# Relational rounds in four chunks, ten one-hot tiles, tile exchanges once a round, and all engine loops written out

## The edit

In the relational passes the ten steps of a round are four chunks of 3, 2, 3 and 2 steps. The products of a chunk lie side by side in one PSUM bank, TensorE signals once a chunk, and VectorE then does the chunk's sums one after the other and makes the one-hots ten steps ahead (five before), in ten tiles. Slots of gathered rows go back when the step has been summed (before: multiplied). All of TensorE's tile work of a round (mean, products, next stage) stands after the fourth step, with one signal for ten transposes, and the stages of one tile are spread over up to six rounds (four before), so seven `LATE` rounds follow instead of five. `dst_all` is gone; keys are made in place and one round later. In all three passes every engine's hardware loop is a Python loop, so the instructions of all iterations stand in the program one after the other.

```diff
-QLOOK = 5
+QLOOK = 10
 ALOOK = 10
-BANKS = 4
...
-LATE = 5
+CHUNKS = ((0, 3), (3, 2), (5, 3), (8, 2))
+PEEL = 8
+MID = 4.5
+WHOLE = 12582912.0
+LATE = 7
...
-        def bank(c, k):
-            return (UN * (c % 2) + k) % BANKS
+        def chunk_at(k):
+            b, = [b for b, (k0, n) in enumerate(CHUNKS) if k0 <= k < k0 + n]
+            return b, CHUNKS[b][0], CHUNKS[b][1]
...
-            for c in range(2):
-                body(0, c, first, True)
-            with eng.Fori(1, 23) as j:
+            for j in range(2):
                 for c in range(2):
                     body(j, c, first, True)
-            with eng.Fori(0, (READ_AT - 46) // 2) as j:
-                for c in range(46, 48):
+            for j in range(2, 23):
+                for c in range(2):
+                    body(j, c, first, True)
+            for c in range(2):
+                body(23, c, False, False, relations=first)
+            for j in range(0, (READ_AT - 48) // 2):
+                for c in range(48, 50):
                     body(j, c, False, False)
-            for c in range(READ_AT, READ_AT + 6):
+            for c in range(READ_AT, READ_AT + PEEL):
                 body(0, c, False, False)
-            with eng.Fori(0, (QROUNDS - READ_AT - 6) // 2) as j:
-                for c in range(READ_AT + 6, READ_AT + 8):
+            for j in range(0, (QROUNDS - READ_AT - PEEL) // 2):
+                for c in range(READ_AT + PEEL, READ_AT + PEEL + 2):
                     body(j, c, False, False)
 
...
-                pg = [psum(st, f"{name}_pg{k}", [P, 512])[0:KW, 0:W1] for k in range(BANKS)]
-                pr = psum(st, f"{name}_pr", [P, 512])
-                pT = [psum(st, f"{name}_pt{k}", [P, 512]) for k in range(2)]
-                po = pT[1][0:TN, 0:D]
+                bank = [psum(st, f"{name}_pg{k}", [P, 512]) for k in range(4)]
+                pg = [bank[b][0:KW, m * W:m * W + W1] for b, (_, n) in enumerate(CHUNKS) for m in range(n)]
+                pr = bank[1][:, 2 * W:2 * W + TN]
+                po = bank[1][0:TN, 2 * W + TN:2 * W + TN + D]
+                pT = [psum(st, f"{name}_pt{k}", [P, 512]) for k in range(3)]
+                spare = pT[2][0:TN, 512 - 2 * W:512]
...
-                        with pool.Fori(0, GROUPS // QSLOTS) as i:
+                        for i in range(0, GROUPS // QSLOTS):
...
-                            gate(act, "act", (s_pe, count_q(upto)))
+                            gate(act, "act", (s_acc, count_q(upto)))
...
-                                if here:
-                                    read(n, odd, later, k, offsets[k])
-                                if chunk and k == 6 and not (isinstance(j, int) and j + 3 >= CT):
+                                if here and k >= UN // 2:
+                                    for m in range(2 * k - UN, 2 * k - UN + 2):
+                                        read(n, odd, later, m, offsets[m])
...
+                        def scaled(j, c):
+
                             n, odd, half, here, later = tile_at(j, c, 1)
+                            if not here:
+                                return
                             S3 = S[odd][:, :].rearrange("p (r f) -> p r f", f=W1)
-                            if here and k == 2:
-                                gate(dve, "dve", (s_sr[odd], 16 * WT * half + 16 * WT))
-                                v.tensor_scalar(inv[:, :], S3[:, :, D], 1.0, None, ALU.max).then_inc(s_c, 1)
-                            if here and k == 3:
-                                dve.wait_ge(s_c, 2 * n + 1)
-                                v.reciprocal(ratio, inv[:, :]).then_inc(s_c, 1)
-                            if here and k == 4:
-                                dve.wait_ge(s_c, 2 * n + 2)
-                                v.tensor_tensor(S3[:, :, 0:D], S3[:, :, 0:D],
-                                                ratio.rearrange("p (r a) -> p r a", a=1).to_broadcast([TN, NREL, D]),
-                                                ALU.mult).then_inc(s_scl, 1)
-                            if here and k in (8, 9):
-                                copied(n, k - 8)
+                            gate(dve, "dve", (s_sr[odd], 16 * WT * half + 16 * WT))
+                            v.tensor_scalar(inv[:, :], S3[:, :, D], 1.0, None, ALU.max).then_inc(s_c, 1)
+                            dve.wait_ge(s_c, 2 * n + 1)
+                            v.reciprocal(ratio, inv[:, :]).then_inc(s_c, 1)
+                            dve.wait_ge(s_c, 2 * n + 2)
+                            v.tensor_tensor(S3[:, :, 0:D], S3[:, :, 0:D],
+                                            ratio.rearrange("p (r a) -> p r a", a=1).to_broadcast([TN, NREL, D]),
+                                            ALU.mult).then_inc(s_scl, 1)
...
+                        def products(j, c):
+
                             n, odd, half, here, later = tile_at(j, c, 2)
-                            if here and k == 0:
-                                copied(n, 2)
-                            if here and k == 4:
+                            if here:
+                                dve.wait_ge(s_t, n + 1)
+                                if not isinstance(n, int) or n >= 1:
+                                    dve.wait_ge(s_m, n)
+                                for m in range(3):
+                                    width = 4 * TN if m < 2 else 2 * TN
+                                    last = v.tensor_copy(St[:, m * 4 * TN:m * 4 * TN + width], pT[m][:, 0:width])
+                                last.then_inc(s_cpy, 1)
+                            n, odd, half, here, later = tile_at(j, c, 3)
+                            if here:
                                 dve.wait_ge(s_m, n + 1)
                                 to = A_all[0:TN, ds(n * D, D)]
                                 v.tensor_tensor(to, to, po, ALU.add).then_inc(s_add, 1)
...
+                            for b, (k0, n) in enumerate(CHUNKS):
                                 if steps_on:
-                                    s, b = UN * i + k, k % QLOOK
-                                    dve.wait_ge(s_pe, s + 1)
-                                    if not (peel and k == 0):
-                                        dve.wait_ge(s_acc, s)
-                                    if not peel:
-                                        gate(dve, "dve", (s_st[k], 16 * i))
-                                    v.scalar_tensor_tensor(acc[k][:, :], acc[(k - 1) % ALOOK][:, :], cont[0:KW, ds(s, 1)], pg[bank(c, k)],
-                                                           ALU.mult, ALU.add).then_inc(s_acc, 1)
-                                    match(s + QLOOK, b, count(groups[k]))
-                                if chunk and 1 <= k <= 5:
-                                    rels.part(dve, j, c, k - 1)
-                                if chunk and c == 1 and k == 9:
-                                    rels.key(dve, j, j + 2)
-                                mean(j, c, k)
-                                then.dve(dve, j, c, k)
-                        v.tensor_copy(colsp, cols[:, 0:KW]).then_inc(s_set, 1)
+                                    dve.wait_ge(s_pe, len(CHUNKS) * i + (b + 1))
+                                    for k in range(k0, k0 + n):
+                                        s = UN * i + k
+                                        if not (peel and k == 0):
+                                            dve.wait_ge(s_acc, s)
+                                        if not peel:
+                                            gate(dve, "dve", (s_st[k], 16 * i))
+                                        v.scalar_tensor_tensor(acc[k][:, :], acc[(k - 1) % ALOOK][:, :], cont[0:KW, ds(s, 1)], pg[k],
+                                                               ALU.mult, ALU.add).then_inc(s_acc, 1)
+                                if b == 1:
+                                    if (chunk or relations) and c == 0 and not (isinstance(j, int) and j == 0):
+                                        rels.key(dve, j - 1, j + 1)
+                                    products(j, c)
+                                    then.products(dve, j, c)
+                                if steps_on:
+                                    for k in range(k0, k0 + n):
+                                        match(UN * i + k + QLOOK, k, count(groups[k]))
+                                if chunk:
+                                    for step in ((0,), (1,), (2, 3), (4,))[b]:
+                                        rels.part(dve, j, c, step)
+                                if b == 0:
+                                    scaled(j, c)
+                                then.dve(dve, j, c, b)
...
+                        def mean(j, c):
+
+                            n, odd, half, here, later = tile_at(j, c, 3)
+                            if here:
                                 if isinstance(n, int) and n == 0:
```

(171 more changed lines are left out.)

87 lines of the change are left out of this document (33 added, 54 removed).

## The program it belongs to

```python
h = maximum(layernorm(x), 0)
edge_type = argmax(edge_attr_42[:, 16:-16], axis=1)                 # 10 relations
def rgcn(h, w_rel, root, bias):                                     # run twice
    seg  = dst * 10 + edge_type
    sums = segment_sum(h[src], seg); cnt = segment_sum(1, seg)
    mean = (sums / maximum(cnt, 1)).reshape(N, 10, 128)
    return einsum('nrd,rdo->no', mean, w_rel) + h @ root + bias
x = x + rgcn(relu(rgcn(h, w_rel1, root1, b1)), w_rel2, root2, b2)
h = maximum(layernorm(x), 0)
xl, xr = h @ W_l, h @ W_r                                           # 4 heads of 32
score  = einsum('ehc,hc->eh', leaky_relu(xr[dst] + xl[src], 0.2), att)
alpha  = segment_softmax(score, dst)
x = x + segment_sum(alpha * xl[src], dst) + bias
```

## Baseline

| | us |
|---|---|
| median of 3 runs | 12438.5 |
| profiled execution | 12437.77 (span 12435.9) |
| GpSimd busy | 9005.2 (72%) |
| TensorE matmul busy | 9026.0 (73%) |
| TensorE weight load busy | 8225.9 (66%) |
| VectorE busy | 7863.1 (63%) |
| ScalarE busy | 2068.7 (17%) |
| first gather of pass 1 starts at | 340.44 |
| first gather of pass 2 starts at | 4330.02 |
| first gather of attention starts at | 8327.72 |
| last gather of attention starts at | 12267.63 |

### One profiled run, no edit

How to read it: one execution, slowest core, us unless ns; L and a number is a source line. 1 busy time by engine, 2 the same in 40 slices (tenths; PEclk the granted TensorE clock), 3 DMA queues, 4 the chain that set the end, 5 groups by cost and what they waited for, 6 DMA issues and landing times. The chain is left out here.

```text
span 12435.9 us, 279497 instructions
## 1 busy us (share of the span) xinstructions
PE 9026.0 (73%) x59599; PEld 8225.9 (66%) x59600; DVE 7863.1 (63%) x17429; ACT 2068.7 (17%) x5956; POOL 9005.2 (72%) x9486
## 2 busy tenths in 40 slices
PE   5566667777777766666777777766777777777777
PEld 4565667777777766666777777765666666666666
DVE  2555546666666655554777777764767666666777
ACT  2000000000000000000000000014444444444442
POOL 0677777777777577777777777757777777777776
PEclk6787888888889888888888888888998888898988
DMA  4666545555555444444555555557888888888887
GB/s 70 133 137 136 111 80 112 112 112 113 112 111 114 97 81 81 80 81 86 114 114 115 116 115 114 114 112 191 238 233 236 236 236 235 235 237 232 236 238 207
DMA packets 1433475, 1823.01 MB, mean 147 GB/s; under 512 B 379591, under 2 KB 998431, under 8 KB 1426692
## 3 DMA queue, kind: packets, MB, share of 16 engines
q0 software_dynamic: 300000, 634.20, 28.0%
q1 hardware_dynamic: 910830, 881.77, 26.8%
q10 hardware_dynamic: 222113, 300.75, 7.8%
HBM read 1355.30 MB, written 458.67 MB: 146 GB/s over the span
## 5 line engine op out<-in xcount | busy, mean ns | idle before, releaser
L700 POOL DMA_INDIRECT p_g<-htab,p_i x6250 | 5924.1, 948 | 1976.9 <-issue 1894.0
L919 PE MATMUL p_pg<-p_g,p_oh 128*120 x33600 | 4853.6, 310 | 1752.5 <-ACTq L726 1174.3
L919 PEld LDWEIGHTS p_pg<-p_g,p_oh 128*120 128x120 f32 x33600 | 4615.6, 215 | 1948.9 <-issue 1931.8
L1293 POOL DMA_INDIRECT a_g<-xlw,a_i x3125 | 2988.0, 956 | 1040.2 <-issue 878.5
L797 DVE SCALAR_TENSOR_TENSOR p_oh<-key,qbase,p_cols 128x600 f32<-128x600 f32 x3370 | 2816.1, 836 | 13.5 <-issue 2.9
L853 DVE SCALAR_TENSOR_TENSOR p_acc<-p_acc,cont,p_pg 120x129 f32<-120x129 f32 x3360 | 1169.0, 348 | 2416.6 <-PE p_pg L919 2097.8
L717 ACT ACTIVATE p_i<-src_i 128x5 int32 (+1 forms) x1240 | 258.3, 208 | 7576.5 <-DMA p_g<-htab,p_i 6755.6
L1766 PE MATMUL a_px<-a_g,ident 128*128 x1450 | 738.9, 595 | 750.0 <-SPq L1348 670.6
L1755 PE MATMUL a_pg<-a_v,a_into 128*128 128x132 f32 x7000 | 989.5, 292 | 130.2 <-DVE A L1680 48.5
L1755 PEld LDWEIGHTS a_pg<-a_v,a_into 128*128 128x128 f32 x7000 | 916.2, 204 | 148.0 <-issue 111.4
L1766 PEld LDWEIGHTS a_px<-a_g,ident 128*128 128x128 f32 x1450 | 244.1, 211 | 825.8 <-issue 824.6
(11 more groups left out here) (233 smaller groups left out, 7272.8 us busy)
## 6 DMA issues: line engine op xcount, KB each, us to landing
a_xj<-xjw ACTq DMA_DIRECT2D x725, 330.0 KB
xjw<-a_g SPq DMA_DIRECT2D x625, 330.0 KB
partial<-p_acc SPq DMA_DIRECT2D x3360, 60.5 KB
a_dst<-in_dst_dram SPq DMA_DIRECT2D x625, 320.0 KB
p_s<-partial SPq DMA_DIRECT2D x2100, 60.5 KB
p_g<-htab,p_i POOLq DMA_INDIRECT x6250
a_g<-xlw,a_i POOLq DMA_INDIRECT x3125
a_xr<-xrw ACTq DMA_DIRECT2D x728, 66.0 KB
```

What stands on the lines that cost most here:

```text
L700: pool.indirect_dma_start(gath[:, (k * G + q) * W:(k * G + q + 1) * W], None, table, bass.IndirectOffsetOnAxis(ap=stage[k][:, q:q + 1], ax ...
L919: last = t.matmul(pg[bank(c, k)], onehot[b][:, q * KW:(q + 1) * KW], gath[:, ds(to + q * W, W1)], start=(q == 0), stop=(q == G - 1))
L1293: pool.indirect_dma_start(gbuf[k][:, q * W:(q + 1) * W], None, xlw, bass.IndirectOffsetOnAxis(ap=stage[k][:, q:q + 1], axis=0)).then_inc(s ...
```

## On the chip

New time over old: 1.0021, so close to no change.

The change made the kernel slower by a fifth of a per cent: the median is 12465.09 us against 12440.36 us of the kernel before, 22 runs each, and the ratio is 1.0021 with a 95% interval of 1.0014 to 1.0027. The time lies inside the range given, but the move is clear of noise and was not forecast.

A forecast was written before the change was run, and what follows sets the result against it. GpSimd's gathers were taken as the bound: 11719 us, plus 340 prologue, 157 between passes and 168 tail, 12384 of 12438 us. Changes of -15 + 24 - 10, about zero, gave 12436 us, range 12395 to 12485 us.

The forecast's parts named there:

- the gathers bound all three stages: GpSimd starts a gather every 1.25 us; 9375 of them make 11719 us, which the change leaves as they are.
- the sum of the ends of the passes: Drains after the last gathers and gaps between passes: -15 + 24 - 10 us, about zero.
- quicker rounds: Steps after a pass's last gather: a round falls from 23.8 to an estimated 20 us, saving about 15 us in two passes.
- two more late rounds in each pass: Ends of the relational passes: an estimated 5 us a round in pass 1 and 7 us in pass 2, 24 us more.
- missing loop turns: Loop ends gone from TensorE, VectorE and ScalarE give back some 10 us at the three drains.
- A term at nothing: Prologue before the first gather: counted at 340 us, with no change forecast.
- loops are off the path: Written-out loops leave the gathers and the 0.3 us between them as they are; only some 10 us at the drains.
- The strongest way to slower: Longer code fetched while DMA is busy stalls GpSimd or its slot hand-back: about 13370 us, likelier 12530; slower by over 0.2%: 0.21.

## Looking back

### Why the prediction was wrong

The forecast was no change, 12436 us; measured was 12465 us, ratio 1.0021.

**That the gathers bound all three stages was right.** A gather takes 0.95 us of GpSimd and 0.30 us pass to the next, before and after. That GpSimd is busy for all of it agrees with the Trainium skill, "Perfetto Trace Analysis", section "DMA Instruction — SWDGE (GPSIMD)": the interval shown is the making of descriptors, not the movement of data. The relaxed TensorE waits 820 us more for groups than before and the kernel is no faster.

**The step that failed is the sum of the ends of the passes, and in it the term for quicker rounds.** The sum was -15 us for quicker rounds after the last gather, +24 us for two more late rounds in each pass, -10 us for missing loop turns. That is -1 us, or 12437.5 us from 12438.5; the 12436 us given is a slip of no weight. Measured in the traces, from the last gather of a pass to its last sum, and from there to the next stage's first gather:

| us | pass 1 | pass 2 | together |
|---|---|---|---|
| kernel before | 42.6 + 27.4 | 43.2 + 44.1 | 157.3 |
| old rounds, all loops written out | 34.6 + 25.7 | 41.8 + 44.6 | 146.6 |
| changed kernel | 32.9 + 45.3 | 42.3 + 52.0 | 172.5 |

- Quicker rounds, forecast at -15 us: the last sum comes 1.7 us sooner in pass 1 and 0.5 us later in pass 2, -1.2 us together. The round after the last gather did get shorter (from one tile's scaling to the next 17.3 and 21.9 us, where the old rounds with the loops written out took 21.8 and 23.4). But in pass 1 VectorE had 20 sums left at the last gather, where the old rounds had 17.
- More late rounds, forecast at +24 us: 19.6 + 7.4 = 27 us. The total was near by luck, since the forecast had 10 us in pass 1 and 14 us in pass 2.
- Loop turns, forecast at -10 us: -10.7 us in the traces, nearly all of it ahead of the last sum. The median of that kernel, 0.9998 of before (0.9989 to 1.0007), neither shows nor excludes it.

So the ends came to +15 us and not to -1. The main cause of the loss is the longer way of the last tile behind the last sum, 27 us in the traces, of which missing loop turns give back some 11. With all loops written out in both, old and new rounds stand 0.23% (29 us) apart in time and 25.9 us in the two gaps. A further pair, traced on another chip, differs by 15.7 + 6.3 us in the gaps and by 18 us in the median (12431.8 us for the new rounds with only VectorE's loop written out, 12413.95 us for the old rounds with all loops written out and slots handed back after the sum). And when the tile stages were put one round earlier, the way from the last sum to the next gather fell by 9.2 and 4.3 us, though that kernel as a whole took 2.9% more than the kernel before, for its transposes held up the steps.

**A term at nothing was the start.** The forecast kept the 340 us ahead of the first gather. The four traces with the new prologue have 343.1 to 347.9 us there, the four with the old one 336.3 to 342.8 us: 5.4 us more on average. No run put the old prologue back. With the 15 us of the ends that is 20 of the 25 us; the other 5 us are less than the attention stage, which the change touches only by its loops, scatters between traces of one pace (3928.7 to 3940.5 us).

The timeline of TensorE in the late rounds of pass 1, changed kernel, shows why a tile takes longer:

```profile
4303.09 0.75 PE L1014 MATMUL p_pt<-y_w,y_ht 128*120 128x128 f32 x2 [10.18 <-DVE y_ht L994]
...
4308.44 1.19 PE L923 MATMUL p_pt<-ident,p_s 120*128 120x120 f32 x10
4314.78 0.75 PE L1014 MATMUL p_pt<-y_w,y_ht 128*120 128x128 f32 x2 [5.15 <-DVE y_ht L994]
...
4316.42 4.47 PE L915 MATMUL p_pg<-p_w,p_st 128*120 128x128 f32 x20
4320.69 1.58 PE L923 MATMUL p_pt<-ident,p_s 120*128 120x120 f32 x10
...
4325.92 4.48 PE L915 MATMUL p_pg<-p_w,p_st 128*120 128x128 f32 x20
```

The last tile was scaled by 4312.6, yet its transposes (L923) start at 4320.69, behind the next-stage rows of an older tile and the products of the tile before it (L915). With one block of tile work a round for each engine, a tile moves on by one stage a round even when nothing else is to be done. TensorE idles between (23.2 us busy of the 44 us behind the last sum), and its clock falls: granted over these 44 us were 0.67, where the 25 us behind the last sum of the kernel with only its loops written out had 0.86. From 4255 to 4290 us, with TensorE busy for 32.2 and 29.5 of the 35 us, it was 0.95 in both. The products of one tile took 4.47 us here, as at the lower level of 1.2 GHz, and 2.44 us for the last tile in that kernel:

```profile
4308.77 2.44 PE L902 MATMUL p_pt<-p_w,p_st 128*120 128x128 f32 x20
```

Rows by window (us; PE, PEld, DVE, ACT, POOL busy; granted clock; DMA share; GB/s), changed kernel and then only loops written out:

```profile
4293.00:4337.00 44.00, 23.16 (x104) 19.95 (x104) 13.32 (x36) 0.00 (x0) 0.00 (x0) 0.67 0.17 39
```

```profile
4291.00:4316.00 25.00, 17.15 (x101) 13.94 (x101) 11.86 (x31) 0.20 (x2) 0.00 (x0) 0.86 0.19 47
```

**That loops are off the path was right for the old rounds and wrong for the new.** With the new rounds and all hardware loops the kernel measured 12650.8 us, ratio 1.0184; with VectorE's relational loop alone written out 1.0014. Two things met. The new rounds leave VectorE half the spare time in pass 2, about 3 us in two rounds instead of 6. And the turn of its loop got dearer: it stands still for 6.0 us there, against 3.0 us in the kernel before and 2.4 us in straight code, so that two rounds take 51.5 us against 46.8 us of gathers. The change is really two parts: new rounds at +1.84%, and the writing-out of one engine's loop, which takes nearly all of that back. The forecast took them as two small independent terms.

**The strongest way to slower, late instruction fetch on GpSimd, was not it.** GpSimd's loops alone written out gave 1.0000, all loops 0.9998. The other candidate, slots handed back only after the sum, gave 0.9999 with the old rounds, and in the changed kernel no wait for a slot is over 0.3 us.

**Open.** No run shortened the end of the changed kernel and nothing else, so its share is read from traces and not shown by undoing it. Why the new prologue takes longer, and why the branch of VectorE's loop in pass 2 takes 3.05 us with the new rounds and 0.24 us with the old, no run shows. That the trace of the changed kernel lies 25 us below its runs fits the pace of its gathers, 3 ns quicker each than in the trace of the kernel before, in 9375 gathers; on which chip it was taken is not on record.

### What to carry to other kernels

Where one engine issues without a break through a stage, spare time made on the others is worth nothing there; what counts is how long the last piece of work takes once that engine has nothing to issue, and every pipeline stage added is paid for at each such end. Test the parts of a change alone and together: a regrouping that takes half of one engine's slack can turn its loop turns, hidden before, into the bound. When a schedule runs without its main work, as in late rounds, consider writing that part for itself, since an order made to hide waits keeps them; no run here tried it. And compare traces only after a look at the pace of a step that the change leaves alone.

### What the runs showed of the hardware

VectorE's loop turn cost more than expected: 6.0 us of standstill at each turn of pass 2 with the new rounds, against 2.4 us at the same place in straight code. The trace splits it: from the end of the branch to the next instruction 3.05 us (median of 48 turns), then 2.3 us for a read of registers that straight code has too. This agrees with the Trainium skill, "Runtime: NRT & Kernel Launch", section "Instruction fetch mechanics", by which a taken branch out of the fetched pages has to wait for its target while straight code is fetched ahead; no trace here shows the fetch itself. The price isn't one of every branch: in the kernel before it was 0.24 us at the same loop, with 315 recorded instructions a turn against 300. VectorE's loop in the attention pass, with 713 a turn, had medians of 3.6 to 3.7 us in the four traces looked at that keep it. Straight code was free within the noise: 15 MB of instructions in the place of 6 MB, with the DMA engines 0.86 busy in the attention pass, at a ratio of 0.9998 (0.9989 to 1.0007).

The same gather took 947 ns in one trace and 944 or 945 ns in seven others, among them one of nearly the same kernel on another chip, and the kernel before had medians of 12440, 12418 and 12413 us in three sets of runs, the last two on different chips. A difference of 0.2% between traces can be the chip's.
